# Output projection and first layernorm of tiles 0 to 11 issued inside the last pair of heads

### What is the reference?

```python
# attention
qg = x @ Wq + bq                      # Q and one gate per head
Q, gate = (qg[..., :D], qg[..., D:])
K = x @ Wk + bk
V = x @ Wv + bv
Q = _rmsnorm(Q, qn_w)                 # per head, 64 wide
K = _rmsnorm(K, kn_w)
scores = jnp.einsum('bhqd,bhkd->bhqk', Q, K) / jnp.sqrt(jnp.float32(HD))
attn = jax.nn.softmax(scores.astype(jnp.float32), axis=-1).astype(Q.dtype)
out = jnp.einsum('bhqk,bhkd->bhqd', attn, V)
out = out * jax.nn.sigmoid(gate)[..., None]
return out @ Wo + bo

# layer
x = _layernorm(x + attention(x), axis=-1)
# experts: sigmoid scores, top 2, silu(x @ w_gate) * (x @ w_up) @ w_down, plus shared expert
x = _layernorm(x + experts(x), axis=-1)
```

### Which lines change?

The list of steps of the output projection and the first layernorm is no longer a stage of its own. It is cut into slots, eight to a token tile, and from the second block of queries of the last pair on, one slot is issued per key tile (two in the steps after the last key tile), as soon as the block that its token tiles need has passed. The attention makes four token tiles per block of queries, so tiles 0 to 11 can start inside the last pair; tiles 12 to 15 and what is left of the others follow the attention. The order inside a tile is spread over the slots: statistics (`st`) and the two ScalarE operations (`sa`) are separate steps. GpSimd and SyncE take their part of tiles 0 to 7 before they wait for the end of the attention. The logits get a place of their own in memory, which the attention does not use late. The arithmetic is the same.

```diff
--- before.py
+++ after.py
@@ -29,6 +29,8 @@
 NSH = NQ // BLK
 NU = NSH + NB
 WR = 3
+EARLY = 8
+LN1_KINDS = ("wo", "p1", "st", "sc", "se", "sa", "xb", "xt", "xe")
 XR = 8
 BC_ORDER = (8, 0, 1, 2, 3, 4, 5, 6, 7, 9, 10, 11)
 PROJ_US = 12 * 4 * 0.53 + 24 * 0.27 + 8 * 8 * 0.3
@@ -98,10 +100,38 @@
         yield 0.0, ("wload", c + 2)
 
 
+def ln1_slots():
+
+
+    for i in range(NT + 2):
+        for m in range(8):
+            slot = []
+            if i < NT:
+                slot.append(("wo", i, m // 4, m % 4))
+            if m == 0 and 1 <= i <= NT:
+                slot += [("p1", i - 1, 1), ("st", i - 1)]
+            if m == 1 and 2 <= i:
+                slot.append(("sc", i - 2))
+            if m == 2 and 2 <= i:
+                slot.append(("se", i - 2))
+            if m == 3 and 1 <= i <= NT:
+                slot.append(("sa", i - 1))
+            if m == 4 and i < NT:
+                slot.append(("p1", i, 0))
+            if m == 5 and 1 <= i <= NT:
+                slot.append(("xb", i - 1))
+            if m == 6 and 1 <= i <= NT:
+                slot.append(("xt", i - 1))
+            if m == 7 and 1 <= i <= NT:
+                slot.append(("xe", i - 1))
+            yield slot
+
+
 def attention_steps():
 
     yield ("s", 0)
     pieces, credit = iter(()), 0.0
+    slots, given, ready = ln1_slots(), 0, 0
     for n in range(NIT + 10):
         if n + 1 < NIT:
             yield ("s", n + 1)
@@ -121,6 +151,12 @@
             credit -= cost
             if step:
                 yield step
+        if n > 128 * (NP - 1) + 40 and (n - 11) % 32 == 31:
+            ready = 32 * ((n - 11) // 32 - NQC * (NP - 1) + 1)
+        for _ in range(1 if n < NIT else 2):
+            if given < ready:
+                given += 1
+                yield from next(slots)
         if 1 <= n <= NIT and (n - 1) % 4 == 3:
             yield ("psum", (n - 1) // 4)
         if n % 128 == 126:
@@ -128,30 +164,8 @@
                 yield step
         if n == 128 * (NP - 1):
             yield ("late",)
-
-
-def ln1_steps():
-
-    for i in range(NT + 3):
-        if i < NT:
-            for hh in range(2):
-                for part in range(4):
-                    yield ("wo", i, hh, part)
-        if 2 <= i < NT + 2:
-            yield ("xt", i - 2)
-        if i >= 3:
-            yield ("sc", i - 3)
-        if i < NT:
-            yield ("p1", i, 0)
-            yield ("p1", i, 1)
-        if 2 <= i < NT + 2:
-            yield ("xe", i - 2)
-        if i >= 3:
-            yield ("se", i - 3)
-        if i < NT:
-            yield ("st", i)
-        if 1 <= i < NT + 1:
-            yield ("xb", i - 1)
+    for slot in slots:
+        yield from slot
 
 
 def ffn_steps():
...
@@ -179,7 +192,7 @@
 def psp_uses():
 
     uses, count, last, held = {}, [0, 0], [0, 0], None
-    for at, step in enumerate(ATT + LN1 + FFN):
+    for at, step in enumerate(ATT + FFN):
         long = step[0] in LONG_END
         keys = [step[:3]] if long else [step]
         if step == ("route", 1):
@@ -334,6 +347,7 @@
         eo = [T(f"eo{i}", (128, D), BF16, A0 + i * 2 * KB) for i in range(4)]
         sqj = T("sqj", (128, D), BF16, A0 + 8 * KB)
         xg += [T(f"xg{i}", (128, D), BF16, A0 + (i + 6) * 2 * KB) for i in range(4, XR)]
+        logits = T("logits", (128, 256), F32, C0 + 47 * KB)
 
         R0 = D0 + 32 * KB
         rt = [T(f"rt{i}", (128, 256), F32, R0 + i * KB) for i in range(10)]
@@ -551,6 +565,8 @@
                                       xT[:, tc * 4096 + d * 512:tc * 4096 + (d + 1) * 512],
                                       start=(d == 0), stop=(d == DC - 1))
                     mm.then_inc(psp_full[b], 1)
+                elif kind in LN1_KINDS:
+                    ln1_pe(t, step)
 
 
         def attention_act(s):
@@ -596,6 +612,8 @@
                     s.wait_ge(small_in, 16 * 6)
                     s.activation(sgate[:, tc * 512:(tc + 1) * 512], X[0:H, :], AF.Sigmoid,
                                  bias=bgate_s[:]).then_inc(psp_free[b], 1)
+                elif kind in LN1_KINDS:
+                    ln1_act(s, step)
 
 
         def attention_dve(v):
@@ -714,6 +732,8 @@
                     v.tensor_tensor(OgT[:, c * NQ + qc * 512:c * NQ + (qc + 1) * 512],
                                     Osb[:, blk % 2 * 512:(blk % 2 + 1) * 512], Gq_sb[:],
                                     ALU.mult).then_inc(og_done, 1)
+                elif kind in LN1_KINDS:
+                    ln1_dve(v, step)
 
 
         def stage_weights(g, i):
@@ -765,6 +785,8 @@
                         g.wait_ge(xr_in[i], 16)
                         g.tensor_tensor(xacc[i][:], xacc[i][:], bob[:],
                                         ALU.add).then_inc(xb_added, 1)
+            for i in range(EARLY):
+                ln1_pool(g, i)
             g.wait_ge(pv_done, NIT)
             g.wait_ge(sum_done, NIT // 16)
             g.dma_start(out=wD[0][:].rearrange("p (m j) -> p m j", m=4),
@@ -772,6 +794,8 @@
             for i in range(12, NT):
                 g.wait_ge(xr_in[i], 16)
                 g.tensor_tensor(xacc[i][:], xacc[i][:], bob[:], ALU.add).then_inc(xb_added, 1)
+            for i in range(EARLY, NT):
+                ln1_pool(g, i)
 
 
         def attention_sp(y):
@@ -789,6 +813,8 @@
                 if i == 0:
                     y.wait_ge(pv_done, 128 * (NP - 1))
                     y.dma_start(out=bob[:], in_=bo_bc).then_inc(bob_in, 16)
+            for i in range(EARLY):
+                ln1_sp(y, i)
             y.wait_ge(pv_done, NIT)
             for i in range(12, NT):
                 y.dma_start(out=xacc[i][:], in_=xkv[i * 128:(i + 1) * 128, :]).then_inc(xr_in[i], 16)
...
@@ -800,94 +826,91 @@
+        def ln1_pe(t, step):
+            kind, g = step[0], step[1]
+            if kind == "wo":
+                _, g, hh, part = step
+                X, b, k = bank(step[:3])
+                if step == ("wo", 0, 0, 0):
+                    t.wait_ge(wo_in, 16)
+                    t.wait_ge(setup_in, 48)
+                if part == 0:
                     t.wait_ge(psp_free[b], k)
...
+        def ln1_act(s, step):
+            if step[0] == "sa":
+                g = step[1]
+                s.wait_ge(mv_op, 2 * g + 2)
+                s.activation(mvc(g, 3), mvc(g, 2), AF.Ln).then_inc(rs_op, 1)
+                s.wait_ge(rs_op, 2 * g + 1)
+                s.activation(mvc(g, 4), mvc(g, 3), AF.Exp, scale=-0.5).then_inc(rs_op, 1)
...
+        def ln1_dve(v, step):
+            kind, g = step[0], step[1]
+            if kind == "p1":
+                hh = step[2]
+                X, b, k = bank(("wo", g, hh))
+                half = xacc[g][:, hh * 512:(hh + 1) * 512]
+                v.wait_ge(psp_full[b], k + 1)
+                v.wait_ge(xb_added, g + 1)
+                v.tensor_tensor(half, half, X, ALU.add).then_inc(psp_free[b], 1)
...
+        def ln1_pool(g, i):
+            g.wait_ge(rs_op, 2 * i + 2)
+            g.wait_ge(x2b_done, i + 1)
+            g.tensor_scalar(xacc[i][:], xacc[i][:], mvc(i, 0), mvc(i, 4), ALU.subtract,
+                            ALU.mult).then_inc(x2_done, 1)
...
@@ -1325,36 +1348,32 @@
 
         def program_pool(g):
             attention_pool(g)
-            ln1_pool(g)
             ffn_pool(g)
             final_pool(g)
 
-        def ln1_sp(y):
-            for g in range(NT):
-                y.wait_ge(x2b_done, g + 1)
-                y.dma_start(out=x2d[g * 128:(g + 1) * 128, :], in_=x2b[g][:]).then_inc(x2d_out, 16)
+        def ln1_sp(y, g):
+            y.wait_ge(x2b_done, g + 1)
+            y.dma_start(out=x2d[g * 128:(g + 1) * 128, :], in_=x2b[g][:]).then_inc(x2d_out, 16)
 
         def program_sp(y):
             attention_sp(y)
-            ln1_sp(y)
+            for g in range(EARLY, NT):
+                ln1_sp(y, g)
             ffn_sp(y)
             final_sp(y)
 
         def program_pe(t):
             attention_pe(t)
-            ln1_pe(t)
             ffn_pe(t)
 
         def program_act(s):
             attention_act(s)
-            ln1_act(s)
             routing_act(s)
             ffn_act(s)
             final_act(s)
 
         def program_dve(v):
             attention_dve(v)
-            ln1_dve(v)
             ffn_dve(v)
             final_dve(v)
 
```

More of the change, by code:

```diff
@@ L171 @@
 ATT = list(prolog_steps()) + list(attention_steps())
-LN1 = list(ln1_steps())
 FFN = list(ffn_steps())
@@ L801, in mvc @@
             return mv[:, g * 8 + k:g * 8 + k + n]
[L803 to L821, removed]
-                    t.wait_ge(psp_free[b], k)
[L823 to L826, removed]
-                    mm.then_inc(psp_full[b], 1)
[L828 to L890, removed]
+        def ln1_pe(t, step):
[7 more added lines that the diff above has]
+                if part == 0:
+                    t.wait_ge(psp_free[b], k)
+                    t.wait_ge(og_done, NP * NQC - NQC + g // 4 + 1)
+                for d in (2 * part, 2 * part + 1):
```

(53 more changed lines are left out.)

### What did one profiled run look like?

One profiled execution on the slowest core, in us unless ns is written; L12 is line 12 of the kernel. 1 busy time (PEld: TensorE's weight loads), 2 busy tenths in 40 slices (PEclk: granted clock), 3 DMA queues, 4 the chain that ended last, 5 costly groups with the idle time before them and its releaser, 6 DMA issues.

```text
span 1955.8 us, 42775 instructions; the slowest of 8 cores (1929.3 to 1955.8 us)
## 1 busy us (share of the span) xinstructions
PE 1636.9 (84%) x14372; PEld 821.8 (42%) x14372; DVE 1209.4 (62%) x1698; ACT 1281.6 (66%) x1405; POOL 355.5 (18%) x298
## 2 busy tenths in 40 slices
PE   4799899899889889989989967768789999999950
PEld 2433423423423423423423412224566666676730
DVE  2478778778778778778778786568663111111127
ACT  0099999999999999999999979930100222222238
POOL 2010100100000010010000061037303333344335
PEclk9899999999999999999999988889899999999985
DMA  9598195096096096096000090031005999995138
GB/s 159 79 105 86 19 111 63 15 114 64 10 116 67 4 119 70 2 120 71 2 2 2 2 213 14 1 76 49 28 21 165 328 318 309 312 322 198 44 106 282
DMA packets 87330, 204.62 MB, mean 105 GB/s; under 512 B 12353, under 2 KB 47553, under 8 KB 76884
## 3 DMA queue, kind: packets, MB, share of 16 engines
q0 software_dynamic: 70384, 163.33, 45.9%
q1 hardware_dynamic: 16740, 38.56, 5.4%
HBM read 273.89 MB, written 79.17 MB: 181 GB/s over the span
## 4 chain that ended last, share of the span: by engine, by line
PE 65%; DVE 12%; issue 10%; ACT 10%; DMA 1%; DVEq 0%; ACTq 0%; another core or an unknown queue 0%; POOL 0%; SPq 0%; POOLq 0%
PE psS L1127 14%; PE psO L451 12%; PE psS L436 12%; ACT Pring L568 8%; PE psP L491 7%; PE psP L535 5%; PE psO L1151 4%; PE psD L1151 3%; DVE Psum L681 3%; PE psP L815 3%; DVE Psum L691 2%; PE psP L1139 2%; PE psP L516 1%; DVE Psum L696 1%; DMA bvb<-bv_bc 1%
## 5 line engine op out<-in xcount | busy, mean ns | idle before, releaser
L568 ACT ACTIVATE Pring<-psS,ecol 128x1024 bf16<-128x1024 f32 x1024 | 1062.1, 1117 | 90.3 <-PE psS L439 76.6
L436 PE MATMUL psS<-Q_sb,K_sb 64*128 64x512 bf16 x1024 | 397.8, 389 | 76.5 <-ACT Pring L568 68.6
L451 PE MATMUL psO<-Pring,Vp 128*64 128x512 bf16 x1024 | 418.2, 408 | 9.7 <-DVE Osb L668 8.8
L453 PE MATMUL psO<-Pring,Vp 128*64 128x512 bf16 x1024 | 419.1, 409 | 0.0
L439 PE MATMUL psS<-Q_sb,K_sb 64*128 64x512 bf16 x1024 | 402.6, 393 | 0.0
L681 DVE TENSOR_TENSOR Psum<-Pring 128x2048 bf16<-128x2048 bf16 x256 | 317.2, 1239 | 18.9 <-ACT Pring L568 17.7
L1189 DVE TENSOR_TENSOR hbuf<-psS,sil 128x1024 bf16<-128x1024 f32 x39 | 47.7, 1223 | 338.9 <-PE psS L1127 192.0
L436 PEld LDWEIGHTS psS<-Q_sb,K_sb 64*128 64x128 bf16 x1024 | 94.9, 93 | 355.3 <-issue 327.5
L491 PE MATMUL psP<-xT,W_p 128*64 128x512 bf16 x1536 | 232.3, 385 | 7.3 <-DVE stats L647 4.2
L451 PEld LDWEIGHTS psO<-Pring,Vp 128*64 128x64 bf16 x1024 | 109.2, 107 | 249.3 <-issue 249.3
L691 DVE TENSOR_TENSOR Psum<-Psum 128x1024 bf16<-128x1024 bf16 x256 | 186.8, 730 | 39.5 <-DVE Psum L681 25.8
(11 more groups left out here) (184 smaller groups left out, 2096.4 us busy)
## 6 DMA issues: line engine op xcount, KB each, us to landing
wg<-w_gate POOLq DMA_DIRECT2D x16, 1024.0 KB, 49.5
wu<-w_up POOLq DMA_DIRECT2D x16, 1024.0 KB, 47.0
wd<-w_down POOLq DMA_DIRECT2D x16, 1024.0 KB, 46.7
eoslot<-eo SPq DMA_DIRECT2D x62, 256.0 KB
xT<-xTc POOLq DMA_DIRECT2D x8, 1024.0 KB, 39.8
xacc<-xkv SPq DMA_DIRECT2D x16, 512.0 KB, 19.0
y<-xacc SPq DMA_DIRECT2D x16, 512.0 KB
W_p<-wqkv POOLq DMA_DIRECT2D x8, 768.0 KB, 7.2
```

What stands on the lines that cost most here:

```text
L436: t.matmul(psS[:, buf * 1024:buf * 1024 + 512], K_sb[wb][0:64, kof:kof + 128], Q_sb[wb][0:64, qof:qof + 512], start=True, stop=True, tile_ ...
L451: t.matmul(psO[0:64, :], Vp[wb][:, vof:vof + 64], Pring[:, pof:pof + 512], start=(kt == 0), stop=(kt == KT - 1), tile_position=(0, 0))
L453: t.matmul(psO[64:128, :], Vp[wb][:, vof + 64:vof + 128], Pring[:, pof + 512:pof + 1024], start=(kt == 0), stop=(kt == KT - 1), tile_posit ...
L568: s.activation(Pring[:, slot * 1024:(slot + 1) * 1024], psS[:, buf * 1024:(buf + 1) * 1024], AF.Exp, bias=ecol[:], scale=0.125).then_inc(e ...
```

### What were the times without the change?

| | |
|---|---|
| median of 3 runs | 1949.23 us (1946.04 to 2102.68) |
| profiled execution, own time | 1957.35 us |
| its span, slowest core (core 3) | 1955.8 us |
| spans of the other cores | 1929.3 to 1947.8 us |
| TensorE busy | 1636.9 us (84%) |
| ScalarE busy | 1281.6 us (66%) |
| VectorE busy | 1209.4 us (62%) |
| GpSimd busy | 355.5 us (18%) |
| last product of attention probabilities with V | 1285.9 us after the span's start |
| first matmul of the shared expert | 1391.73 us after the span's start |

### What was expected?

ScalarE set the last pair's pace before; with the change three engines would be nearly full there. The terms -64 + 29 + 6 - 3 gave -32 us, so 1917 us, range 1893 to 1943 us.

### Faster or slower?

Run time went down by 0.56%.

| | before | after |
|---|---|---|
| median of 12 runs each | 1961.76 us (1946.04 to 2102.68) | 1943.60 us (1935.41 to 2056.92) |
| ratio of the undisturbed executions | | 0.9944, 95% interval 0.9917 to 0.9972 |
| 85 key tiles of the last pair that can carry slots (all cores, median) | 90.0 us, 1.06 us each | 129.2 us, 1.52 us each |
| last product with V to the first matmul of the shared expert | 105.2 us | 52.7 us |
| from there to the first matmul of the routed experts | 95.3 us (median; core 3 104.7 us) | 95.2 us (median without cores 4 and 5; core 3 94.9 us) |

The change is worth 0.56%, some 11 us, against the 32 us of the forecast. In some executions of either kernel cores of one die or both run longer at a lower clock (cores 4 and 5 of the changed kernel's profiled execution, 1985.5 and 1990.1 us), so the ratio is taken from the others and is what counts.

The account below looks back on a forecast made before the run.

Parts of the forecast that it names:

- 12 of 16 token tiles leave the stage behind the attention, 64 us, and the half-empty start gives 3 us more: Output projection and first layernorm: 12 tiles at 5.33 us leave, 64 us less; the old stage's half-empty start returns 3 us.
- filling and draining: Output projection and first layernorm stage of 99.8 us: about 14 us outside the 5.33 us cycles, claimed to stay.
- A key tile grows from 1.07 to 1.37 us, 29 us, and GpSimd's normalizations cost 6 us: Last pair of heads: nearly full engines, waits and bursty sums add 0.30 us to 96 key tiles; eight moved normalizations add 6.
- waits as a lump: Last pair: in-order engines wait for each other eight times per token tile, counted within about 1.37 us per key tile.
- GpSimd's normalizations beside VectorE's sums cost 6 us: Last pair: eight GpSimd normalizations of 3.8 us each move beside VectorE's bf16 sums, put at 6 us.
- The early bias additions: GpSimd's additions already do harm: with 34.8 us in 40, VectorE was busy 35 us for 16 instructions, ScalarE only 27.
- Three engines are nearly full: Last pair, per key tile: TensorE 1.20 us and VectorE 1.17 us against ScalarE's 1.07, so nothing is hidden for free.

### Why the forecast had the direction but three times the size

The forecast was 32 us less, measured were about 11. Four steps of it are judged here, with the largest error first.

**"12 of 16 token tiles leave the stage behind the attention, 64 us, and the half-empty start gives 3 us more." This was the mis-sized term, and the step that failed.** The stretch from the last product with V to the shared expert fell from 105.2 to 52.7 us, by 52.5 and not by 67. To see where the 14.5 us are, a collision that stands in both kernels has to be taken out first.

GpSimd adds the output bias to tiles 12 to 15 in four back-to-back operations right after the attention, and in the changed kernel VectorE's normalization of tile 10 falls beside them (core 3, timeline: start, us, engine):

```profile
1336.35 9.24 POOL L796 TENSOR_TENSOR xacc<-xacc,bob 128x1024 f32<-128x1024 f32 x4
...
1338.65 8.66 DVE L892 TENSOR_SCALAR x2b<-xacc,mv 128x1024 bf16<-128x1024 f32 x1
```

It takes 8.66 us; alone it takes 0.81. With the four additions left out the stretch was 45.6 us in place of 52.7 on five cores, and 47.4 us on three. With normalization, transposition and copy issued a slot or two earlier, the normalization got through beside the additions on two of eight cores, in 0.8 and 1.0 us, and the stretch was 46.5 us on these two and 54.2 to 56.3 on the other six, where it took 8.6 to 9.0 us. The kernel before paid for the same collision, on another operation, the product of the gate and the attention output (OgT; before, core 3, timeline and then one row of the chain of waits):

```profile
1292.00 9.24 POOL L774 TENSOR_TENSOR xacc<-xacc,bob 128x1024 f32<-128x1024 f32 x4
...
1293.91 7.62 DVE L714 TENSOR_TENSOR OgT<-Osb,Gq_sb 128x512 bf16<-128x512 bf16 x1 [0.17 <-DVE Gq_sb L711]
...
1301.45 1.27 DVE L856 TENSOR_TENSOR xacc<-xacc,psP 128x512 f32<-128x512 f32 x2
```

```profile
1296.83 4.62 issue
```

On its core 4 the same product took 0.79 us beside the same additions, and the stretch was 98.0 us where the other seven cores had 104.9 to 105.6. So the collision cost about 7 us before and about 7 us after. It was visible beforehand, in part as the 4.62 us of "issue", inside the 14 us that the forecast called filling and draining and kept; it is a loss of both kernels and no part of the error. The Trainium skill, page SBUF — State Buffer, section "SBUF: two separate sides", says that for some operations of VectorE, those with two inputs in SBUF among them, VectorE and GpSimd share a pair of ports as an exclusive lock, held for a whole instruction, and that the one that comes second fully blocks. The traces agree that the one held doesn't share but stands still: a held normalization ended 10.95 to 10.96 us after the start of the first addition, whether it began 1.68 or 2.33 us after it. They differ in how long: it outlasted all the remaining additions (instructions of 2.3 us), not one.

Without the collision the stretch went from 98.0 us to 45.6 us, where the forecast's 67 us less would have made 31.0. The 14.6 us between are these two:

- 10.1 us: tile 12's projection began 15.7 us after the last product with V, against 5.6 us for tile 0's in the kernel before. Not all of tiles 0 to 11 had left by then. Slots are given from key tile 938 of 1024, one each, so 86 of the 96 fit; ten are left, 1.25 token tiles, or 7 us at the 5.48 us a tile takes there. They run after the last key tile as a chain of VectorE, ScalarE and TensorE that waits at every link. Issuing the last block's epilogue ahead of the ten slots made the stretch only 1 us shorter, and tile 12's projection began no earlier. That the ten slots' chain is the cause is read from the count and the chain of waits; no run left them out.
- 4.5 us: from tile 12's projection to the shared expert the changed kernel without the additions took 29.9 us. The kernel before took 92.4 us from tile 0's projection on the core without the collision; less the 64 and the 3 us of the forecast that is 25.4. The half-empty start gave nothing back.

**"A key tile grows from 1.07 to 1.37 us, 29 us, and GpSimd's normalizations cost 6 us": right in sum, off in the mechanism.** The key tiles that carry slots took 1.52 us, 129.2 us for 85 against 90.0, so 39 us and not 35. The split is by the chain: a key tile without any wait takes 1.20 us on TensorE, as summed up (0.66 us for scores and product with V and 0.54 us for two projection matmuls); that is 0.14 us over ScalarE's pace of 1.06, 12 us in 85. Transposition and expert scores come on top of the 1.20, since I had put them inside it. Of the 27 us that are left, 12.7 are one wait, and the other 14 or so (transpositions, expert scores, the ends of blocks, short waits) weren't separated. The wait is this: TensorE needs, for the first projection of each token tile, the bank of the tile transposed before, and VectorE copies that tile only after its burst of sums. The change issues the copy one slot too late for the burst. With the normalization, transposition and copy a slot or two earlier, so that the copy stands ahead of the burst, the pace fell to 1.40 us, the last pair by 10 us, and the wait was gone; the kernel took 0.9898 of the time of before in place of 0.9944 (intervals 0.9859 to 0.9936 and 0.9917 to 0.9972). I had foreseen waits as a lump; the code told which one: the burst comes at steps with (n - 1) % 4 == 3, right behind slot 6, and the copy is in slot 7.

**"GpSimd's normalizations beside VectorE's sums cost 6 us": about 4.** With all of them moved behind the attention the last pair was 4 us shorter, but the stretch behind it 2.5 us longer, and the ratio stayed at 0.9938. Beside them 4 of 22 first sums of a burst were lengthened (1.82 and 2.08 for 1.22 us, 3.2 us in all on VectorE), and the wait for the copy behind the burst grew from 9.7 to 12.7 us. With the copy ahead of the burst no sum was lengthened, though the normalizations still ran in the last pair, so these 4 us lie inside the 10 us of the reordering and don't add to them. The early bias additions are much worse, as forecast from before's row. Changed kernel, groups in 1137 to 1182 us, then in 900 to 1100 us, where GpSimd is idle (count, busy us, mean ns, idle before):

```profile
L786 POOL TENSOR_TENSOR xacc<-xacc,bob 128x1024 f32<-128x1024 f32 x12 | 33.5, 2808 | 9.2 <-DMA bob<-bo_bc 6.5 <-DMA xacc<-xkv 2.5
...
L699 DVE TENSOR_TENSOR Psum<-Pring 128x2048 bf16<-128x2048 bf16 x7 | 16.6, 2364 | 0.3
...
L709 DVE TENSOR_TENSOR Psum<-Psum 128x1024 bf16<-128x1024 bf16 x6 | 11.8, 1962 | 1.0 <-DVE Psum L699 0.7
```

```profile
L699 DVE TENSOR_TENSOR Psum<-Pring 128x2048 bf16<-128x2048 bf16 x44 | 53.5, 1215 | 0.0
...
L709 DVE TENSOR_TENSOR Psum<-Psum 128x1024 bf16<-128x1024 bf16 x43 | 29.8, 693 | 6.7 <-DVE Psum L699 4.6
```

**"Three engines are nearly full": TensorE alone, and only once the wait is gone.** In the stretches with slots TensorE was busy 83 to 85%, VectorE 77 to 78%, ScalarE 70 to 72%. With the copy ahead of the sums TensorE was busy 69.6 of 75 us, 93%, so it was the engine next to set the pace. Leaving out half of the projection's matmuls, with the copy still in its place, helped little: the pace went from 1.52 to 1.49 us. How much of that is TensorE's lower granted clock (0.82 in place of 0.97) and how much the wait for the copy isn't settled.

The main cause of the outcome, then: 52.5 us were gained behind the attention, where the forecast had 67, against 39 us given back inside the last pair, where it had 35 (13 us net in the traces, 11 us in the timed runs). 10 of the 39 us are where the copy of the transposed tile stands, what GpSimd's normalizations cost included, and 10.1 of the 14.6 us missing from the gain are the late start of tile 12. The direction was right because the saving was larger than the cost, as forecast; that the cost inside the last pair came within 4 us of the forecast was in part luck, since its main wait wasn't in it by name. Nothing behind the shared expert's start moved in the median (95.3 and 95.2 us to the first matmul of the routed experts); on core 3 alone it was 104.7 us before and 94.9 us after.

### What carries over to other kernels?

When work of one stage is threaded into another, lay the two step lists side by side for every engine and look for a buffer that is freed behind a burst; here that one place cost 10 us. Count how many slots fit before the host stage ends, since what doesn't fit becomes a chain with nothing to hide under. And look for long operations of one engine next to a GpSimd instruction in the old trace, and compare the cores: an operation of 0.42 us that took 7.62 us on seven cores and 0.79 on the eighth was worth 7 us of the stretch there, which neither kernel collected.

### What did the runs show of the hardware?

- GpSimd's tensor_tensor with two inputs in SBUF, four in a row of 2.3 us each, held up single VectorE operations for the whole rest of the series: 0.42 us became 7.62 to 8.82 us (bf16 product) and 0.81 us became 8.63 to 9.28 us (float32 to bf16 tensor_scalar). This happened on 41 of the 48 cores in six kernels. On the other seven (one core of the kernel before, two with the copy issued earlier, one with half of the projection left out, three with the last block's epilogue ahead of the ten slots) the operation got through in 0.78 to 1.38 us, and an addition behind it took up to 2.79 us. What decides between the two isn't told by these runs; the distance from the first addition doesn't (begun 1.91 and 2.06 us after it the normalization got through, at 1.95 and 2.19 us it was held).
- GpSimd's tensor_scalar (3.78 us, one input in SBUF) held up VectorE's sums only near its own start: a sum of 1.22 us begun 0.18 to 0.44 us after it ended 2.26 to 2.27 us after it, so it took 2.08 or 1.82 us; begun 1.29 us after it or later, it took 1.22 us.
- TensorE relieved of half of the projection's matmuls (94 of them became 46 in 75 us) was granted 0.82 of the clock and not 0.97, so part of the stretch ran at 1.2 GHz, where scores took 0.54 us and not 0.32; the relief brought 3 us of the 10 expected.
- Two matmuls of 128x512 threaded between scores and product with V took 0.54 us; in the stage of their own sixteen took 3.63 us, 0.45 us for two.
